# Order of the opening on one core: ones rows, statistics and scaling of a tile, weight halves, mask constants and Hadamard weights

## The diff under test

- VectorE fills rows 32 to 63 and 96 to 127 of the first Ks before the first tile's statistics; GpSimd fills the second Ks and the ones of Vg after the reciprocal deviations of all five early tiles. GpSimd no longer fills the first Ks.
- Each of the three projection weights has a semaphore of its own; ScalarE and the first qk products wait for the Q and K weights alone, the first v product for the V weights.
- The list FRONT becomes lnT 0, then for each tile qk 0, qk 1, the transpose of the next tile, v. VectorE takes a tile's statistics ahead of the lo half of the former tile's qk 0 and its scaling behind it.
- The lo half of the V weights is made behind the first qk 0; the mask constants during tile 2; the halves of bias and output weights in stage -1, step 4.
- The load of W2 is issued between the stores of tiles 2 and 3.

```diff
--- before.py
+++ after.py
@@ -96,8 +96,8 @@
 W13_AT = [(1, 5), (2, 5), (3, 5), (4, 5)]
 LAST = {"normalise_o": (10, 1), "oc_hi": (11, 0), "oc_lo": (11, 1)}
 NONE = {"normalise_o": None, "oc_hi": None, "oc_lo": None}
-FRONT = [("lnT", 0, 0), ("lnT", 0, 1)] + [use for a in range(4) for use in
-                                          ([("qk", 0, a), ("qk", 1, a), ("v", 0, a)] + [("lnT", 0, a + 2)] * (a < 2))]
+FRONT = [("lnT", 0, 0)] + [use for a in range(4) for use in
+                           [("qk", 0, a), ("qk", 1, a)] + [("lnT", 0, a + 1)] * (a < 3) + [("v", 0, a)]]
 
 
 def plan_of(second, maxima, front, wo_stage):
@@ -303,10 +303,10 @@
 
         consts_in = sem("consts_in")
         rest_in = sem("rest_in")
-        proj_in = sem("proj_in")
+        proj_in = [sem(f"proj_in{n}") for n in range(3)]
         w2_in = sem("w2_in")
         w13_in = sem("w13_in")
-        small_set, ones_set = sem("small_set"), sem("ones_set")
+        small_set, ones_set = sem("small_set"), [sem(f"ones_set{n}") for n in range(2)]
         spare_set = sem("spare_set")
         bf_set = sem("bf_set")
         hi_set = sem("hi_set")
@@ -395,7 +395,7 @@
             def stack(t, par, part, stored=None):
 
                 if t < 2:
-                    sp.wait_ge(ones_set, t + 1)
+                    sp.wait_ge(ones_set[t], 2 - t)
                 else:
                     if t < 4:
                         sp.wait_ge(qk_rest, 80 * 4)
@@ -511,10 +511,10 @@
 
             load_early(0)
             sp.dma_start(identF[:], ident).then_inc(consts_in, 16)
-            for dst, src in ((raw_q, wqT), (raw_k, wkT)):
-                sp.dma_start(dst, src.rearrange("(k p) n -> p k n", p=P)).then_inc(proj_in, 16)
+            for n, (dst, src) in enumerate(((raw_q, wqT), (raw_k, wkT))):
+                sp.dma_start(dst, src.rearrange("(k p) n -> p k n", p=P)).then_inc(proj_in[n], 16)
             load_early(1)
-            sp.dma_start(raw_v, wvT.rearrange("(k p) n -> p k n", p=P)).then_inc(proj_in, 16)
+            sp.dma_start(raw_v, wvT.rearrange("(k p) n -> p k n", p=P)).then_inc(proj_in[2], 16)
             for a in range(2, 5):
                 load_early(a)
             for dst, src in ((hadF, had), (upF, upper), (raw_wo, woT.rearrange("(k p) n -> p k n", p=P)),
@@ -527,8 +527,8 @@
             stack(0, 0, "Q0")
             stack(0, 0, "K0")
             store_front(2, 0)
+            sp.dma_start(raw_w2, w2T.rearrange("(c p) n -> p c n", p=P)).then_inc(w2_in, 16)
             store_front(3, 0)
-            sp.dma_start(raw_w2, w2T.rearrange("(c p) n -> p c n", p=P)).then_inc(w2_in, 16)
             for a in range(2, 4):
                 sp.wait_ge(qk_first[a], 80)
             stack(0, 0, "K1")
@@ -734,9 +734,10 @@
             pe.wait_ge(consts_in, 16)
             pe.wait_ge(small_set, 1)
             for kind, j, a in FRONT:
-                if (kind, j, a) == ("qk", 0, 0):
-                    pe.wait_ge(hi_set, 3)
-                    pe.wait_ge(lo_set, 3)
+                if (kind, j, a) in (("qk", 0, 0), ("v", 0, 0)):
+                    n = 2 if kind == "qk" else 3
+                    pe.wait_ge(hi_set, n)
+                    pe.wait_ge(lo_set, n)
                 for i in range(2):
                     x_part(kind, j, i, a)
             pe.wait_ge(bf_set, 2)
@@ -830,6 +831,12 @@
                 act.wait_ge(o_out[c], after(o_out[c], 16 * t))
                 copy(On[:, c, :], Vp[:, :]).then_inc(o_copy, 1)
 
+            def late_weights():
+                act.wait_ge(rest_in, 64)
+                act.wait_ge(small_set, 1)
+                copy(bo_r[0][0:1, :], bo_row).then_inc(hi_set, 1)
+                copy(wo[0][:], raw_wo).then_inc(hi_set, 1)
+
             def hadamard_out():
                 for n in range(2):
                     act.wait_ge(had_done, n + 1)
@@ -843,6 +850,7 @@
                 tail = TAIL.places if t > 15 else LAST if t == 15 else NONE
                 for s in range(NS):
                     if (t, s) == (-1, 4):
+                        late_weights()
                         hadamard_out()
                     for place in range(2):
                         if ffn_stage:
@@ -880,16 +888,11 @@
                 if ffn_stage and second or t == 20:
                     normalise(3, yr, t - 5, f_nmr, f_yn)
 
-            act.wait_ge(proj_in, 48)
-            copy(wqk[0][:, :, 0:D], raw_q).then_inc(hi_set, 1)
-            copy(wqk[0][:, :, D:2 * D], raw_k).then_inc(hi_set, 1)
-            copy(wv[0][:], raw_v).then_inc(hi_set, 1)
+            for n, (dst, src) in enumerate(((wqk[0][:, :, 0:D], raw_q), (wqk[0][:, :, D:2 * D], raw_k), (wv[0][:], raw_v))):
+                act.wait_ge(proj_in[n], 16)
+                copy(dst, src).then_inc(hi_set, 1)
             for use in FRONT:
                 x_reader(*use, reused=False)
-            act.wait_ge(rest_in, 64)
-            act.wait_ge(small_set, 1)
-            copy(bo_r[0][0:1, :], bo_row).then_inc(hi_set, 1)
-            copy(wo[0][:], raw_wo).then_inc(hi_set, 1)
             each_body(body)
 
 
@@ -996,12 +999,22 @@
                 dve.wait_ge(m_hi, 2 * t + c + 1)
                 minus_hi(mcat[:, c, :, 1, :], m0[:, :, q], mcat[:, c, :, 0, :]).then_inc(m_cat, 1)
 
+            def split(n):
+                dst, src, hi = ((wqk[1][:, :, 0:D], raw_q, wqk[0][:, :, 0:D]), (wqk[1][:, :, D:2 * D], raw_k, wqk[0][:, :, D:2 * D]),
+                                (wv[1][:], raw_v, wv[0][:]), (bo_r[1][0:1, :], bo_row, bo_r[0][0:1, :]),
+                                (wo[1][:], raw_wo, wo[0][:]))[n]
+                dve.wait_ge(hi_set, n + 1)
+                minus_hi(dst, src, hi).then_inc(lo_set, 1)
+
             def body(t, par, second, maxima, front, wo_stage, ffn_stage):
                 uses, plan = uses_of(second, maxima, front, wo_stage, ffn_stage), plan_of(second, maxima, front, wo_stage)
 
                 tail = TAIL.places if t > 15 else LAST if t == 15 else NONE
                 c, f, y = t - 4, t - 5, t - 5 if second else t - 6
                 for s in range(NS):
+                    if (t, s) == (-1, 4):
+                        split(3)
+                        split(4)
                     m = (2 * s, 2 * s + 1) if maxima else ()
                     for place in range(2):
                         if front and (s, place) == (1, 0) and not (t == -1):
@@ -1053,33 +1066,26 @@
             for n in range(2):
                 nc.vector.memset(bo_r[n][:].bitcast(F32), 0.0)
             nc.vector.memset(spare[:], 0.0).then_inc(small_set, 1)
-            def split(n):
-                dst, src, hi = ((wqk[1][:, :, 0:D], raw_q, wqk[0][:, :, 0:D]), (wqk[1][:, :, D:2 * D], raw_k, wqk[0][:, :, D:2 * D]),
-                                (wv[1][:], raw_v, wv[0][:]), (bo_r[1][0:1, :], bo_row, bo_r[0][0:1, :]),
-                                (wo[1][:], raw_wo, wo[0][:]))[n]
-                dve.wait_ge(hi_set, n + 1)
-                minus_hi(dst, src, hi).then_inc(lo_set, 1)
-
-            def early_ln(a):
-                dve.wait_ge(x_in[a], 16)
-                front_stats(a, early=True)
-                front_ln(a, early=True)
-
-            early_ln(0)
+            for rows in (slice(32, 64), slice(96, 128)):
+                nc.vector.memset(Ks[0][rows, :, :].bitcast(F32), 1.0).then_inc(ones_set[0], 1)
+            dve.wait_ge(x_in[0], 16)
+            front_stats(0, early=True)
+            front_ln(0, early=True)
             split(0)
-            early_ln(1)
             split(1)
-            split(2)
             for kind, j, a in FRONT:
+                if (kind, j) == ("qk", 0):
+                    dve.wait_ge(x_in[a + 1], 16)
+                    front_stats(a + 1, early=True)
                 x_reader(kind, j, a)
-                if (kind, j, a) == ("lnT", 0, 1):
-                    early_ln(2)
-                if kind == "qk" and j == 1 and a < 2:
-                    early_ln(a + 3)
-            split(3)
-            split(4)
-            nc.vector.tensor_copy(identB[:], identF[:]).then_inc(bf_set, 1)
-            nc.vector.tensor_scalar(maskB[:], upF, NEG, None, ALU.mult).then_inc(bf_set, 1)
+                if (kind, j) == ("qk", 0):
+                    front_ln(a + 1, early=True)
+                if (kind, j, a) == ("qk", 0, 0):
+                    split(2)
+                if (kind, j, a) == ("qk", 1, 2):
+                    dve.wait_ge(rest_in, 64)
+                    nc.vector.tensor_copy(identB[:], identF[:]).then_inc(bf_set, 1)
+                    nc.vector.tensor_scalar(maskB[:], upF, NEG, None, ALU.mult).then_inc(bf_set, 1)
             each_body(body)
 
 
@@ -1180,16 +1186,11 @@
 
             nc.gpsimd.memset(spare_p[:], 0.0).then_inc(spare_set, 1)
             pool.wait_ge(small_set, 1)
-            rstd(0, a_ve, a_rs, 0)
+            for a in range(5):
+                rstd(0, a_ve, a_rs, a)
+            nc.gpsimd.memset(Ks[1][:].bitcast(F32), 1.0).then_inc(ones_set[1], 1)
             for i in range(2):
```

(9 more changed lines are left out.)

## The computation

```python
def attn(x, Wq, Wk, Wv, Wo, bo):
    q, k, v = (heads(x @ W.T) for W in (Wq, Wk, Wv))
    scores = jnp.einsum('bhqd,bhkd->bhqk', q, k) / math.sqrt(Dh)
    attn = jax.nn.softmax(jnp.where(causal, scores, -jnp.inf), axis=-1)
    return merge(jnp.einsum('bhqk,bhkd->bhqd', attn, v)) @ Wo.T + bo
def ffn(x, W1, W2, W3):
    return fwht(jax.nn.silu(x @ W1.T) * (x @ W3.T)) @ W2.T
x = x + layernorm(attn(layernorm(x), Wq, Wk, Wv, Wo, bo))
x = x + layernorm(ffn(layernorm(x), W1, W2, W3))
```

## Baseline

| what | value |
|---|---|
| median of 3 runs | 952.62 us |
| profiled execution, its own time | 948.06 us |
| its span in the trace | 946.1 us |
| mean granted TensorE clock | 0.972 |
| PE busy | 878.5 us (93%) |
| VectorE, ScalarE, GpSimd busy | 644.2, 527.2, 320.2 us |

### One profiled run, no edit

The page is one execution under the profiler, slowest core; times in us unless marked ns, Lnnn a source line. Parts: engine busy times, 40 slices in busy tenths (PEclk is TensorE's granted clock), DMA queues, the critical chain, the costliest instruction groups (busy, mean ns, idle before and its releaser), DMA issues.

```text
span 946.1 us, 18864 instructions
## 1 busy us (share of the span) xinstructions
PE 878.5 (93%) x6928; PEld 590.6 (62%) x6928; DVE 644.2 (68%) x1324; ACT 527.2 (56%) x925; POOL 320.2 (34%) x534
## 2 busy tenths in 40 slices
PE   3888799998999999999999999999999999999996
PEld 3755343453556676666667676666565656588896
DVE  5657766676787676767777676776868675356653
ACT  2333564656666565575655565565747475744443
POOL 2007422222332342423333332433333333345444
PEclk9988997989999999999999999999999999999998
DMA  3647252324433223332333223212222212111100
GB/s 113 219 113 267 90 203 68 113 74 145 138 97 108 77 71 109 97 119 71 115 99 108 60 79 119 86 52 75 64 69 67 72 51 87 37 60 56 46 13 23
DMA packets 79308, 88.20 MB, mean 93 GB/s; under 512 B 12785, under 2 KB 61554, under 8 KB 79218
## 3 DMA queue, kind: packets, MB, share of 16 engines
q1 hardware_dynamic: 79218, 87.00, 28.6%
HBM read 48.43 MB, written 38.01 MB: 91 GB/s over the span
## 4 chain that ended last, share of the span: by engine, by line
PE 70%; ACT 10%; DVE 9%; issue 5%; POOL 4%; DMA 1%; SPq 1%; POOLq 0%; DVEq 0%; ACTq 0%
PE Rp L560 23%; PE Vp L689 13%; PE Rp L672 11%; PE Rp L637 8%; PE Rp L651 8%; ACT Pt L825 6%; PE Rp L661 4%; DVE m L985 4%; DVE st L906 1%; POOL rs L1092 1%; ACT work L816 1%; POOL hh_lo L1120 1%; DVE work L918 1%; DVE work L978 1%; PE Rp L587 1%
## 5 line engine op out<-in xcount | busy, mean ns | idle before, releaser
L985 DVE TENSOR_REDUCE m<-Rp 128x2 f32<-128x1024 f32 (+3 forms) x384 | 361.5, 954 | 114.9 <-PE Rp L651 65.1
L825 ACT ACTIVATE Pt<-Rp 128x1024 f32<-128x1024 f32 (+3 forms) x384 | 307.6, 809 | 124.0 <-PE Rp L672 119.9
L689 PE MATMUL Vp<-Pt,Vg 128*32 128x512 f32 (+3 forms) x1536 | 173.4, 511 | 7.2 <-POOL Pt L1108 7.2
L672 PE MATMUL Rp<-Qs,Ks 50*128 50x512 f32 (+3 forms) x768 | 172.2, 446 | 7.3 <-DVE m L985 4.6
L651 PE MATMUL Rp<-Ks,Qs 48*128 48x512 f32 (+3 forms) x768 | 149.3, 384 | 22.3 <-ACT Pt L825 13.1
L672 PEld LDWEIGHTS Rp<-Qs,Ks 50*128 50x128 f32 x768 | 73.1, 187 | 152.8 <-issue 88.1
L1120 POOL TENSOR_TENSOR hh_lo<-work,hh_hi 128x256 fp32r<-128x256 f32 x128 | 93.7, 741 | 86.5 <-ACT hh_hi L760 86.3
L1105 POOL TENSOR_TENSOR spare_p<-spare_p 1x1 f32<-1x1 f32 x128 | 24.0, 187 | 272.1 <-ACT Pt L825 271.9
L975 DVE SCALAR_TENSOR_TENSOR hw<-work,Rp 128x256 f32<-128x256 f32 x128 | 53.7, 420 | 90.1 <-ACT work L801 80.2
L560 PE MATMUL Rp<-nT_hi,w_hi 128*128 128x256 f32 x512 | 108.6, 293 | 0.0
L651 PEld LDWEIGHTS Rp<-Ks,Qs 48*128 48x128 f32 x768 | 76.1, 192 | 48.8 <-ACT Pt L825 29.3
(11 more groups left out here) (114 smaller groups left out, 1269.0 us busy)
## 6 DMA issues: line engine op xcount, KB each, us to landing
Qs<-qk_scratch SPq DMA_DIRECT2D x136, 96.0 KB, 2.2
Ks<-qk_scratch SPq DMA_DIRECT2D x136, 96.0 KB, 2.2
o_scratch<-On SPq DMA_DIRECT2D x32, 256.0 KB, 2.7
qk_scratch<-qk_hi SPq DMA_DIRECT2D x28, 256.0 KB, 3.2
qk_scratch<-qk_hi SPq DMA_DIRECT2D x12, 512.0 KB, 2.8
qk_scratch<-qk_lo SPq DMA_DIRECT2D x24, 256.0 KB, 3.2
work<-in_x SPq DMA_DIRECT2D x21, 256.0 KB, 2.9
work<-o_scratch SPq DMA_DIRECT2D x32, 128.0 KB
```

The lines of the kernel that those rows point to most:

```text
L672: mm = nc.tensor.matmul(pair("score", 2 * s + p, t)[:, half, 0:n], Ks[par][lo:lo + 50, p, kb * P:(kb + 1) * P], Qs[par][lo:lo + 50, p, q0: ...
L689: mm = nc.tensor.matmul(Vp[32 * h:32 * h + 32, CH - n:CH], Vg[par][:, kb, h, :], Pt[:, s % 2, h, 0:n], start=(kb == 0), stop=(kb == 4 * c ...
L825: nc.scalar.activation(Pt[:, s % 2, 2 * p:2 * p + 2, 0:n], pair("score", 2 * s + p, t)[:, :, 0:n], ACT.Exp, scale=SCALE).then_inc(exp_done, 1)
L985: nc.vector.tensor_reduce(dst, pair("max", k, t)[:, :, 0:w], AX.X, ALU.max, negate=True).then_inc(m_red, 1)
```

## Measured

The kernel now needs 0.57% less time.

The changed kernel takes 945.37 us (median of 20 runs, 942.87 to 949.54) against 951.25 us (20 runs, 943.85 to 956.58) for the kernel before: a ratio of 0.9943, 95% interval 0.9921 to 0.9964. That is 5.9 us less. The profiled execution took 944.14 us.

A forecast was written before the change was run, and what follows sets the result against it. TensorE, busy nine tenths of nearly every slice behind the opening, was taken as the bound, so the opening's gain reaches the end. 5.4 + 2.4 - 1.6 - 0.4 = 5.8 us, kept as 5.2: 947.0 us, range 941.5 to 952.5.

The forecast's parts named there:

- The start of the first product: Opening: V weights land at 10.39 us, then copy and both halves; first product near 12.4 us instead of 17.84, 5.4 earlier.
- The slowed scaling: Opening, before the first product: second tile's scaling on VectorE, slowed to about 2.2 us while GpSimd fills Ks.
- The cost of the new order inside the loop: Opening's loop: next transpose waits 2.02 us under one product of 1.42; 0.8 us lost for two tiles, 1.6 in all.
- 0.4 us for a transpose: Opening: an added transpose on TensorE, subtracted from the gain as 0.4 us.
- The wait behind the opening: Before the first maxima: mask constants and four small splits leave the path; the 2.59 us wait mostly goes, 2.4 us counted.
- a way to slower: Late GpSimd fills and W2 load make TensorE idle, granted clock drops in other stretches: 956 us; over 1% slower, chance 0.04.
- The colliding W2 load: Behind the opening: with later VectorE-bound maxima it may take back a little, so 5.2 us kept of 5.8.

## Review

### Why the prediction was right

Forecast were 947.0 us and a gain of 5.2 us (which from the 952.62 us before would have been 947.4); measured were 945.37 us and 5.9 us, ratio 0.9943 (0.9921 to 0.9964). The main cause of the gain is that TensorE gets through the opening earlier and then meets no long wait: its first product starts at 12.52 instead of 17.84 us, and the 2.59 us in which it waited behind the opening for the mask constants are gone, while W2, which it needs next, is loaded 7.7 us earlier (issued at 34.14 instead of 41.84 us). Its first maxima, the first matmuls behind the opening, start 4.57 us earlier, and the first group's values are summed 5.25 us earlier (87.49 instead of 92.74 us). Nothing behind the opening was changed, and TensorE is busy nine tenths of nearly every slice there, so most of the lead reaches the end: the last such sum came 3.37 us earlier and the span was 4.0 us shorter.

The mechanism was the one forecast, but the closeness of the total is in part luck: the cost inside the opening was 1.4 us larger than said, and a gain through the clock, which the sum did not have, made up for it.

- The start of the first product: forecast 12.4 us from the landing of the V weights, one copy, the hi half and the lo half; measured 12.52 us. Right.
- The slowed scaling, 2.18 us beside GpSimd's fill against 0.73 without, was taken as a part of the start. With the fills put back on GpSimd in the changed kernel the scaling took 2.18 us again, but the first product came only 0.26 us later, since the V weights' copy, which the forecast had as the last to end, covers it. With the old order of the products put back it came at 14.46 us, so of the 5.3 us the order gives 1.9 and the rest of the change 3.4. The Trainium skill, "SBUF — State Buffer", section "Who interferes with whom", says that VectorE in a mode with two ports and GpSimd block each other for a whole instruction. The trace of the kernel before agrees: GpSimd's fill takes 1.80 us from 7.72 us, and the scaling, started at 7.81 us, ends at 9.99 us, 0.47 us behind the fill.
- The cost of the new order inside the loop: forecast 1.6 us of waits and 0.4 us for a transpose. The waits were 0.79 and 0.71 us, right. But the last V product ended at 35.90 instead of 37.81 us (its last row's start and length), so of 5.32 us only 1.9 were left: the opening's loop cost 3.4 us and not 2.0. This is the term that was mis-sized; 1.5 us of it are the waits, 0.9 us are transposes (0.51, 0.63 and 0.63 us against twice 0.44 us on the chain), the last microsecond was not tracked down.
- The wait behind the opening: forecast 2.4 us back; all of 2.59 us came, and the first maxima led by 4.57 us, not 5.8. With the constants put back alone in the changed kernel the wait was 2.59 us again and the ratio 0.9962 (0.9920 to 1.0004). The reason given, that stores and stacks come about 6 us earlier, held for the first store (16.87 instead of 22.42 us) but not for the second stacks, issued at 43.06 instead of 43.31 us.
- What made up for it was not in the sum: the clock. The forecast named it only as a way to slower. Before, TensorE idles for 2.4 of the six microseconds from 38 us, and the granted clock is 0.55 in the next six, so mostly at the lower of its two levels (1.2 instead of 2.4 GHz); after, it stays at 1.00 until 56 us. From the first maxima to the Hadamard matmuls the kernel before took 9.14 us and the changed one 7.37, and so the lead grew by 1.77 us, of which 0.85 us went again by the first maxima of the second half, 0.78 us of it in the new wait there. Of eight traces, four (the kernel before, the same with the constants moved alone, and the changed kernel with the constants or with the old order put back) had a wait of 2.6 to 3.1 us between the opening and 50 us, and in each the clock fell at that wait, from 0.3 us before its end to 2.2 us behind it; four had none longer than 0.81 us there, and in none of them did it fall before 55 us. In all eight it fell once more or for the first time between 55 and 64 us, behind three shorter waits (0.44, 0.49 and 1.23 us in the changed kernel), so the change takes away one such stretch and not all. Over 12 and 23 runs taken side by side the mean clock is 0.9713 against 0.9677, and at equal clock the gain is 4.0 of 7.1 us. That the idle time lowers the clock fits all eight traces and was not tested by itself. The Trainium skill, "TensorE: Matmul & The Clock Gate", section "HAM oscillation — how this bites in real kernels", describes this, a wait for data after which TensorE starts again at the lower level. The trace agrees that the lower level follows the wait, though in the kernel before TensorE first ran 2.2 us at the higher one.
- The prediction added up what the order and the constants give, and that they simply add was wrong. With the constants' move alone in the kernel before, the first maxima came 3.16 us earlier and the Hadamard matmuls then waited 3.05 us for W2, whose load stood behind late stores: ratio 0.9996 (0.9962 to 1.0029). With the old order put back alone in the changed kernel, the first maxima came at the same time (35.89 us), but the second stacks were 1.9 us later and TensorE waited 2.66 us for them: 0.9972 (0.9936 to 1.0008). So up to the first maxima the order earns nothing on TensorE, whose 1.9 us at the start the loop takes back; what it earns is that the first store goes out at 16.87 instead of 18.81 us. At equal clock the constants are worth 0.7 us alone and 2.0 us on top of the rest, the order 2.1 us on top of the rest, each uncertain by about one; that they gain by each other is shown by the waits in the traces and only hinted at by the times. The order with neither of the others was not run.
- The colliding W2 load was rightly named as a cost. With the load put back behind tile 3's stores the stacks started at 38.21 instead of 43.06 us and the 0.78 us wait was gone; the single time was 939.66 us, so in the trace this part of the change works against the rest, and what it costs in time one run does not settle. With the constants moved alone in the kernel before, TensorE did wait for W2, so whether the early load helps under the old order stays open.

### What to carry to other kernels

An opening has more than one queue that sets its end: before moving work off one engine, follow the transfers behind it too, and ask which wait comes next when this one goes (here, with the constants moved alone, 3.16 us gained turned into 3.05 us of waiting for a load). Doing work for the first store early can pay even when the engine that computes it ends no sooner. And compare kernels at equal granted clock as well as by their medians: where 0.01 of mean clock is 6 us, medians of ten runs hide parts worth 2 us. A change can move the clock itself, so both numbers belong in the account.

### What the runs showed of the hardware

- A single execution's time goes with its mean granted clock: over 42 runs of one kernel from 0.956 to 0.977, the fastest, 942.51 us, at 0.977 and the slowest, 958.68 us, at 0.956.
- A VectorE fill of 32 partitions by 2048 fp32 takes 1.76 us, and GpSimd's fill of 128 partitions by 2048 takes 1.80 us: filling two flanks of 32 cost VectorE twice what the whole tile cost GpSimd, 0.48 us of issue between them not counted. A VectorE fill of 128 partitions was not run.
- With the new order and the fills on VectorE, ScalarE's copy of the V weights, which waits for their landing, started between 9.69 and 10.54 us in four executions, and the first product followed 1.98 to 2.09 us later, between 11.78 and 12.52 us.
